# Gathering the third expert group's rows block by block, in a fused feed-forward, attention, feed-forward kernel

## The chip, the cores and the metric

The kernel runs on one core of one Trainium2 chip, in one launch. The metric is the device time of that launch in microseconds (us): 309.76 us, the median of three runs that lie between 309.47 and 310.27 us. The core has five engines, each with an instruction queue of its own that is worked off in order: TensorE (PE in the profile), VectorE (DVE), ScalarE (ACT), GpSimd (POOL) and SyncE (SP). They wait for each other through semaphores.

## The reference

The input is 4 x 512 = 2048 tokens of width 128. Two mixture-of-experts layers stand around one causal attention:

```
def ffn(x, router_w, w1, w2):            # E = 8 experts, H = 512, top 2
    probs = softmax(x @ router_w.T)
    topv, topi = top_k(probs, 2)
    topv = topv / (topv.sum(-1) + 1e-9)
    cw = (one_hot(topi, 8) * topv[..., None]).sum(1)
    h = gelu(einsum('td,edh->teh', x, w1))
    y = einsum('teh,ehd->ted', h, w2)
    return einsum('te,ted->td', cw, y)

x = x + 0.5 * ffn(layernorm(x))
x = x + attention(layernorm(x))          # causal, one head, width 128
x = x + 0.5 * ffn(layernorm(x))
```

Everything is computed in float32. Only the two chosen experts of a token need to be computed.

## The kernel before

The 2048 tokens are 16 tiles of 128, in two groups of 8 tiles (GROUPS = 2, GT = 8). Each group goes through each feed-forward layer as one "route": route 0 and 1 are groups 0 and 1 in the first layer, route 2 and 3 the same groups in the second. What follows calls the rows of route 2 the third group.

A route sorts the 2 x 1024 (token, expert) pairs into slots. A slot is a place in a list of 23 blocks of 128 (MAX_BLOCKS = 23), in which every block belongs to one expert. VectorE's `route(r)` makes `slot_of` (which slot each pair goes to), and `expert_at` (the expert of each block), with small matrix products on TensorE (`ranks`) in between. It is a generator: each `yield` ends a piece, and the caller puts the pieces between other work.

An expert phase then goes through 46 blocks (two groups) in steps. In step s TensorE transposes block s (`xT`), multiplies block s-2 by w1 (L1073) and block s-4 by w2 (L1085); ScalarE copies the expert's w1 and applies gelu; VectorE copies `xT` and the result `yb` out of PSUM; SyncE stores `yb` of block s-4. Four buffers rotate (UNROLL = 4, LAG = 4).

There are two ways in which a block's rows come into SBUF:

- Routes 0 and 1 (first expert phase): the normalised rows are written once to DRAM in token order (`xn_rows`). VectorE makes the inverse of the slot table from one-hot matrices (`slot_block`, `slot_row`, `in_block`, `block_rows16`, two of `at_row16`, L786 to L801), TensorE multiplies them (`rows`, L1046, 16 products of 23 columns), and VectorE copies the result to `row_in` (L814). GpSimd then gathers each block with one indirect DMA (`gather_in`, L476), 23 for a group.
- Route 2 (first half of the last expert phase): GpSimd scatters the normalised rows to their slots in a DRAM table `slots_in` with 16 indirect DMAs (`scatter(2)`, L488), one per tile and choice. All 16 must have landed before SyncE loads the first block from the table (L386, L332). The table has been filled with finite values beforehand (`fill_part`, L350). Route 3 does the same with the table `numbered_slots`, whose rows carry their final place as a last column (`scatter(3)`, also L488; the 23 loads wait at L391).

The queue of GpSimd in this part is: 8 tiles normalised, scatter(2), scatter(3), then for each block of the last group `store_final` (a scatter of `yb` to the final rows, L511) and, for four blocks of five, one of the 16 gathers that bring back the third group's results (L500). scatter(3) also waits for `slot_of` of route 3, which VectorE makes piece by piece beside the steps of the last phase.

Order of the work around the change: after the first expert phase come the gathers of its results, then attention over group 0 (`attend(0)`), the normalisation and routing of group 0 for the second layer (`route(2)`), attention over group 1 (`attend(1)`), and the last expert phase. On VectorE all of `route(2)` is done before `attend(1)`; `attend` makes a row maximum of each of 8 units (L903) three units ahead, and finishes a unit at L908 to L910. After it VectorE does four pieces (the inverse square roots of group 1 and the normalisation of four tiles, L705 to L732) before it copies the first `xT` of the last phase (L844). TensorE, ScalarE and SyncE run part of the last phase as hardware loops of four steps (`Fori`); the first phase is written out step by step.

## Time and profile before

| what | value |
|---|---|
| median of three runs | 309.76 us (309.47 to 310.27) |
| the profiled execution | 308.63 us, span 306.9 us |
| mean granted TensorE clock | 0.928 of full |
| PE busy | 242.5 us, 79% |
| DVE busy | 153.6 us, 50% |
| ACT busy | 143.5 us, 47% |
| POOL busy | 159.5 us, 52% |

The profile is of one execution; its span is from the first to the last instruction and leaves out 1.7 us of that execution's own time. Start times are counted from the start of the span. In the span the first expert phase ends at about 122 us, the first attention half runs from about 130 to 146 us, the second from 162 to 181 us, the last expert phase from 190 to 290 us, and the rest is the return of the last rows. A busy share is a mean over these stages, so the stage decides.

### The profile page before, as it was taken

To read this page: it belongs to the slowest core of one execution; us is meant where nothing else is said; L and a number is where in the kernel's file an instruction comes from. 1 tells how busy PE (TensorE), PEld (TensorE's weight loads), DVE (VectorE), ACT (ScalarE), POOL (GpSimd) and SP (SyncE) were. 2 spreads that over 40 slices of the span, in tenths; PEclk is the share of its full clock that TensorE was granted. 3 is DMA by queue.
4 is the path that set the end of the run, shared out by engine and by line. 5 is a ranking of instruction groups with operands and counts; after the bars stand their busy time and mean duration, and the time that the engine had idled before them with its cause. 6 is when DMAs were issued, how large, how long until landed. Compare 5 with 4: busy or idle time off the path is not lost.

```text
span 306.9 us, 6711 instructions
## 1 busy us (share of the span) xinstructions
PE 242.5 (79%) x1985; PEld 226.9 (74%) x1986; DVE 153.6 (50%) x675; ACT 143.5 (47%) x280; POOL 159.5 (52%) x187
## 2 busy tenths in 40 slices
PE   1503999999999999896786942999999999998200
PEld 1502899999999999655655632999999999997200
DVE  4789345832222466778967773375222223333225
ACT  4231745655656665453432520855655665556000
POOL 4805777147777750377272772004770067777740
PEclk9999999999999999999559895899999999999955
DMA  6980424525877331121000112113443223231225
GB/s 198 344 237 26 122 77 85 58 60 176 272 194 102 88 87 36 43 53 52 17 2 9 51 53 73 42 51 88 121 116 87 72 72 94 81 100 57 68 74 185
DMA packets 34254, 29.33 MB, mean 96 GB/s; under 512 B 4824, under 2 KB 29152, under 8 KB 34224
## 3 DMA queue, kind: packets, MB, share of 16 engines
q1 hardware_dynamic: 29312, 18.65, 20.3%
q0 software_dynamic: 4768, 9.78, 14.1%
q10 hardware_dynamic: 144, 0.52, 0.4%
q8 instruction: 16, 0.26, 0.3%
q14 instruction: 14, 0.11, 0.1%
HBM read 15.68 MB, written 13.26 MB: 94 GB/s over the span
## 4 chain that ended last, share of the span: by engine, by line
PE 55%; POOL 16%; issue 11%; DVE 9%; DMA 7%; ACT 1%; POOLq 1%; SPq 0%; DVEq 0%
PE bank L1073 23%; PE bank L1085 22%; POOL y_rows L500 7%; POOL slots_in L488 5%; PE bank L1064 3%; POOL final_rows L511 3%; PE bank L1030 2%; DVE xs L871 2%; PE bank L1014 1%; DMA xb_first<-xn_rows,row_in 1%; POOL xb_first L476 1%; PE bank L1107 1%; DVE xa L732 1%; DMA router_rows<-in_L_ffn_router_w 1%; DMA y_rows<-final_rows 1%
## 5 line engine op out<-in xcount | busy, mean ns | idle before, releaser
L1073 PE MATMUL bank<-xT,w_block 128*128 128x128 f32 x736 | 99.9, 280 | 0.0
L1085 PE MATMUL bank<-w_sb,act 128*128 x736 | 97.1, 275 | 1.5 <-DVE yb L857 1.3
L1073 PEld LDWEIGHTS bank<-xT,w_block 128*128 128x128 f32 x736 | 91.7, 196 | 0.6 <-issue 0.2
L1085 PEld LDWEIGHTS bank<-w_sb,act 128*128 128x128 f32 x736 | 89.4, 192 | 1.9 <-issue 1.9
L573 ACT ACTIVATE act<-bank 128x512 f32<-128x512 f32 x92 | 54.9, 597 | 59.4 <-PE bank L1073 59.0
L857 DVE COPY yb<-bank 128x128 f32<-128x128 f32 x92 | 26.7, 290 | 102.3 <-PE bank L1085 90.0
L567 ACT COPY w_block<-w_sb 128x512 f32 x92 | 56.4, 613 | 22.8 <-issue 22.4
L476 POOL DMA_INDIRECT xb_first<-xn_rows,row_in x46 | 43.7, 949 | 34.1 <-DVE row_in L814 20.3
L500 POOL DMA_INDIRECT y_rows<-slots_out,slot_of x48 | 46.3, 964 | 28.4 <-DMA slots_out<-yb 14.0
L511 POOL DMA_INDIRECT final_rows<-yb,row_of x23 | 22.2, 964 | 22.7 <-DVE row_of L847 15.9
L844 DVE COPY xT<-bank 128x128 f32<-128x128 f32 x92 | 26.0, 283 | 12.3 <-PE bank L1064 11.6
L488 POOL DMA_INDIRECT numbered_slots<-xn_numbered,slot_of x16 | 15.4, 963 | 28.8 <-DVE slot_of L782 24.2
L871 DVE SCALAR_TENSOR_TENSOR xs<-y_rows,gate,xs 128x128 f32<-128x128 f32 x64 | 18.2, 344 | 9.4 <-DMA y_rows<-final_rows 5.8
L488 POOL DMA_INDIRECT slots_in<-xn,slot_of x16 | 15.4, 965 | 11.1 <-DVE slot_of L782 6.6
L1064 PE MATMUL bank<-ident,xb_numbered 128*128 128x128 f32 x46 | 13.3, 290 | 9.7 <-DMA xb_numbered<-slots_in 9.5
L464 POOL TENSOR_SCALAR xn<-xs,moments,rstd 128x128 f32<-128x128 f32 x16 | 13.0, 821 | 10.7 <-DVE rstd L715 10.7
L1064 PE MATMUL bank<-ident,xb_first 128*128 128x128 f32 x46 | 13.4, 292 | 4.9 <-DMA xb_first<-xn_rows,row_in 4.8
L544 ACT COPY nT<-bank 128x512 f32<-128x512 f32 x12 | 6.9, 583 | 19.5 <-PE bank L1014 19.4
L591 ACT ACTIVATE probs<-bank,neg_max 128x128 f32<-128x128 f32 (+3 forms) x16 | 8.4, 526 | 15.1 <-DVE neg_max L903 15.1
L681 DVE BATCH_NORM_STATS2 stats<-xs 128x6 f32<-128x128 f32 x48 | 12.9, 278 | 4.5 <-DMA xs<-in_L_attn_x 4.0
L1064 PEld LDWEIGHTS bank<-ident,xb_numbered 128*128 128x128 f32 x46 | 6.9, 150 | 10.3 <-issue 9.9
L1143 PE MATMUL bank<-V,probs_T 128*128 128x128 f32 x80 | 12.6, 294 | 0.9 <-ACT probs_T L600 0.9
(124 smaller groups left out, 244.6 us busy)
## 6 DMA issues: line engine op xcount, KB each, us to landing
slots_out<-yb SPq DMA_DIRECT2D x69, 64.0 KB
w_sb<-in_L_ffn_w SPq DMA_DIRECT2D x8, 512.0 KB, 7.9
xb_numbered<-numbered_slots SPq DMA_DIRECT2D x23, 64.5 KB, 1.9
slots_in<-w_sb SPq DMA_DIRECT2D x4, 368.0 KB
xb_numbered<-slots_in SPq DMA_DIRECT2D x23, 64.0 KB, 1.9
numbered_slots<-numbered SPq DMA_DIRECT2D x3, 387.0 KB
xs<-in_L_attn_x SPq DMA_DIRECT2D x4, 256.0 KB, 4.0
out<-xs SPq DMA_DIRECT2D x8, 128.0 KB, 1.8
```

The source lines that it names most:

```text
L476: pool.indirect_dma_start(xb_first[:, b, :], None, xn_rows[g], bass.IndirectOffsetOnAxis(ap=row_in[g][:, b:b + 1], axis=0)).then_inc(x_fet ...
L488: pool.indirect_dma_start(here, bass.IndirectOffsetOnAxis(ap=slot_of[g][:, k, t:t + 1], axis=0), rows, None).then_inc(scattered[g], 16)
L500: pool.indirect_dma_start(y_rows[g][:, t, k, :], None, slots_out[g], bass.IndirectOffsetOnAxis(ap=slot_of[g][:, k, t:t + 1], axis=0)).then ...
L511: pool.indirect_dma_start(final_rows, bass.IndirectOffsetOnAxis(ap=row_of[:, b:b + 1], axis=0), yb[G % UNROLL][:], None).then_inc(final_st ...
L567: nc.scalar.copy(w1_block[k][:], w1_sb[:, bass.ds(offset[s - 1], H)]).then_inc(w1_copied, 1)
L573: nc.scalar.activation(act[k][:], h_ps[(c - 2) % 2][:], ACT.Gelu).then_inc(act_ready, 1)
L844: v.tensor_copy(xT[k][:], xT_ps[c % 2][:, 0:P]).then_inc(xT_copied, 1)
L857: v.tensor_copy(yb[k][:], y_ps[c3 % 2][:, 0:D]).then_inc(y_copied, 1)
L871: add = v.scalar_tensor_tensor(tile, y_rows[g][:, t, k, :], gate[g][:, k, t:t + 1], tile, ALU.mult, ALU.add)
L1064: nc.tensor.transpose(xT_ps[k][:, 0:P], tokens, ident[:]).then_inc(xT_ready, 1)
L1073: mm = nc.tensor.matmul(h_ps[k][:, q * P:(q + 1) * P], w1_block[c2 % UNROLL][:, q * P:(q + 1) * P], xT[c2 % UNROLL][:], start=True, stop=True)
L1085: mm = nc.tensor.matmul(y_ps[k][:, 0:D], act[c3 % UNROLL][:, q * P:(q + 1) * P], w2_sb[:, bass.ds(at + q * D, D)], start=(q == 0), stop=(q ...
```

## The change

The rows of the third group are no longer scattered into `slots_in` but gathered like those of the first two. The table `slots_in`, its filling, the 16 scatters and the 23 loads by SyncE are gone. In their place:

- VectorE makes the inverse table of route 2 as well. Its pieces are put into `attend(1)`, one after the finish of each unit: unit 0 `slot_block` to `block_rows16`, units 1 and 2 one `at_row16` each, unit 3 `past`, `expert_f` and `expert_at`, unit 4 `row_in`.
- TensorE makes the 16 products `rows(2)` behind unit 4's last product (THIRD_ROWS_AT_UNIT = 4).
- SyncE stores the normalised rows of group 0 to `xn_rows[0]`.
- GpSimd issues 23 gathers (`gather_in(2)`) where the 16 scatters were.
- The numbered table is filled four steps earlier in the first phase.
- The hardware loops of TensorE, ScalarE and SyncE in the last phase are written out.

```diff
-            def load(g, b, c, i):
...
-                here, source = (xb_numbered[k], numbered_slots) if last else (xb[k], slots_in)
-                sp.dma_start(here[:], source[bass.ds(b * P, P), :]).then_inc(x_loaded[k], 16)
...
+            for s in range(BLOCKS + LAG):
+                if s >= LAG:
+                    store(s - LAG)
+                if 0 <= s - FIRST_FILL < FILL_PARTS:
+                    fill_part(s - FIRST_FILL)
+            sp.wait_ge(xn_ready, 2 * GT)
+            sp.dma_start(xn_rows[0].rearrange("(p t) d -> p t d", p=P), xn[0][:]).then_inc(xn_stored[0], 16)
+            for s in range(BLOCKS):
+                if s == MAX_BLOCKS - UNROLL:
+                    sp.wait_ge(scattered, 16 * TOP * GT)
+                if s >= MAX_BLOCKS - UNROLL and s + UNROLL < BLOCKS:
+                    load_last(s + UNROLL - MAX_BLOCKS)
+                if LAG <= s < MAX_BLOCKS + LAG:
+                    store(BLOCKS + s - LAG)
...
+            def gather_in(r):
+                g = r % GROUPS
+                pool.wait_ge(xn_stored[g], 16 * (r // GROUPS + 1))
+                pool.wait_ge(rows_known, r + 1)
                 for b in range(MAX_BLOCKS):
-                    c = g * MAX_BLOCKS + b
+                    c = r * MAX_BLOCKS + b
                     if c >= UNROLL:
                         pool.wait_ge(x_fetched[c % UNROLL], 16 * (c // UNROLL))
-                    if g:
-                        pool.wait_ge(xT_ready, b + 1)
+                    if r:
+                        pool.wait_ge(xT_ready, c - MAX_BLOCKS + 1)
...
             normalise_rows(2)
-            pool.wait_ge(xn_ready, 2 * GT)
-            pool.wait_ge(slots_filled, 16 * FILL_PARTS)
-            scatter(2)
+            gather_in(2)
             pool.wait_ge(slots_numbered, 16 * FILL_PARTS)
             pool.wait_ge(second_copied, GT // 2)
-            scatter(3)
+            scatter_last()
...
             copy_values(1)
+            for _ in range(2):
+                next(pieces)
+            attend(1, lambda u: next(pieces, None))
             rest(pieces)
-            attend(1, lambda u: None)
...
                     mix(*units[u])
+                    if a and u == THIRD_ROWS_AT_UNIT:
+                        rows(2)
```

Lines of the kernel after are numbered 60 to 66 lower than those of before in this part. VectorE's queue before, from the end of `route(2)` into `attend(1)`; `expert_at` is the last result of the route, `neg_max` a unit's row maximum:

```order
L782 CAST slot_of<-slot_f 128x16
L804 TENSOR_TENSOR past<-block_no,last_block 1x161
L807 TENSOR_REDUCE expert_f<-past 1x23
L808 TENSOR_SCALAR expert_at<-expert_f 1x23
L903 TENSOR_REDUCE neg_max<-bank 128x1 x4
L908 RECIPROCAL row_inv<-row_sum 128x1
L910 SCALAR_TENSOR_TENSOR xs<-bank,row_inv,xs 128x128
L681 BN_STATS stats<-xs 128x6
```

The first two units end here and nothing of the route is left. The same place in VectorE's queue after:

```order
L716 CAST slot_of<-slot_f 128x16
L837 TENSOR_REDUCE neg_max<-bank 128x1 x4
L842 RECIPROCAL row_inv<-row_sum 128x1
L844 SCALAR_TENSOR_TENSOR xs<-bank,row_inv,xs 128x128
L721 TENSOR_SCALAR slot_block<-slot_of 128x16
L722 TENSOR_SCALAR slot_row<-slot_of 128x16
L724 TENSOR_TENSOR in_block<-any_block_no,slot_block 128x368
L727 TENSOR_TENSOR block_rows<-in_block,token_row 128x368
L615 BN_STATS stats<-xs 128x6
L837 TENSOR_REDUCE neg_max<-bank 128x1
```

The maxima now follow `slot_of` directly, and four instructions stand between unit 0's finish and the maximum of unit 4. GpSimd's queue before, from the gathers of the first phase's results to the first final store:

```order
L500 DMA y_rows<-slots_out,slot_of 128x128 x32
L464 TENSOR_SCALAR xn<-xs,moments,rstd 128x128 x8
L488 DMA slots_in<-xn,slot_of 2944x128 x16
L488 DMA numbered_slots<-xn_numbered,slot_of 2944x129 x16
L511 DMA final_rows<-yb,row_of 4992x128 x2
```

All but the last two lines lie before the last expert phase. GpSimd's queue after, at the same place:

```order
L436 DMA y_rows<-slots_out,slot_of 128x128 x32
L403 TENSOR_SCALAR xn<-xs,moments,rstd 128x128 x8
L416 DMA xb_first<-xn_rows,row_in 128x128 x23
L424 DMA numbered_slots<-xn_numbered,slot_of 2944x129 x16
L447 DMA final_rows<-yb,row_of 4992x128 x2
```

Twenty-three gathers stand in place of 16 scatters, ahead of the scatter of route 3.

## Rows read from the trace of the kernel before

**Rows 1.** The page: chain that ended last, share of the span by engine.
```profile
PE 55%; POOL 16%; issue 11%; DVE 9%; DMA 7%; ACT 1%; POOLq 1%; SPq 0%; DVEq 0%
```

**Rows 2.** Timeline: start us, us, engine, line, op, out<-in, count [idle before <-releaser]; POOL, first of the third group's 16 scatters.
```profile
166.09 1.07 POOL L488 DMA_INDIRECT slots_in<-xn,slot_of  x1 [6.55 <-DVE slot_of L782]
```

**Rows 3.** Timeline: PE and DVE where the last phase begins.
```profile
189.66 0.94 PE L1064 MATMUL bank<-ident,xb_numbered 128*128 128x128 f32 x2 [9.54 <-DMA xb_numbered<-slots_in]
190.15 0.29 DVE L844 COPY xT<-bank 128x128 f32<-128x128 f32 x1 [5.28 <-PE bank L1064]
```

**Rows 4.** Timeline: POOL and SP, route 3's scatters and first load.
```profile
210.33 1.04 POOL L488 DMA_INDIRECT numbered_slots<-xn_numbered,slot_of  x1 [24.23 <-DVE slot_of L782]
...
229.36 0.95 POOL L488 DMA_INDIRECT numbered_slots<-xn_numbered,slot_of  x1 [0.30 <-issue]
...
232.50 0.33 SPq L332 DMA_DIRECT2D xb_numbered<-numbered_slots  x1
```

**Rows 5.** Timeline: PE, transposes of blocks 22 and 23 of the last phase.
```profile
232.57 0.27 PE L1064 MATMUL bank<-ident,xb_numbered 128*128 128x128 f32 x1
...
234.47 0.32 PE L1064 MATMUL bank<-ident,xb_numbered 128*128 128x128 f32 x1
```

**Rows 6.** Timeline: POOL, the first final store and the last.
```profile
245.26 0.96 POOL L511 DMA_INDIRECT final_rows<-yb,row_of  x1 [14.94 <-DVE row_of L847]
...
294.99 0.96 POOL L511 DMA_INDIRECT final_rows<-yb,row_of  x1 [0.31 <-issue]
```

**Rows 7.** Timeline: DVE in the second attention half and just behind it.
```profile
165.15 0.31 DVE L804 TENSOR_TENSOR past<-block_no,last_block 1x161 f32<-1x161 f32 x1
166.04 0.82 DVE L903 TENSOR_REDUCE neg_max<-bank 128x1 f32<-128x128 f32 x3
...
175.00 0.69 DVE L903 TENSOR_REDUCE neg_max<-bank 128x1 f32<-128x512 f32 x1
...
180.23 0.35 DVE L910 SCALAR_TENSOR_TENSOR xs<-bank,row_inv,xs 128x128 f32<-128x128 f32 x1
...
183.66 1.21 DVE L732 TENSOR_SCALAR xn_numbered<-xs,moments,rstd 128x128 f32<-128x128 f32 x4
```

**Rows 8.** Windows: us, busy (count), clock, DMA share, GB/s of DVE; first half, second half.
```profile
130.67:138.62 7.95, 6.07 (x23) 1.00 0.21 52
166.04:175.00 8.96, 6.05 (x23) 0.81 0.13 44
```

**Rows 9.** Timeline: DVE, the inverse table of route 1.
```profile
55.16 0.17 DVE L787 TENSOR_SCALAR slot_block<-slot_of 128x16 int32<-128x16 int32 x1
...
56.72 0.29 DVE L844 COPY xT<-bank 128x128 f32<-128x128 f32 x1
...
57.12 1.21 DVE L798 TENSOR_TENSOR at_row<-col_no,slot_row 128x1024 f16<-128x1024 f32 x1
58.25 0.28 DVE L844 COPY xT<-bank 128x128 f32<-128x128 f32 x1
...
63.34 0.17 DVE L814 CAST row_in<-bank 128x23 int32<-128x23 f32 x1
```

**Rows 10.** Timeline: POOL, the 23 gathers of group 1 and the instruction behind.
```profile
64.25 0.94 POOL L476 DMA_INDIRECT xb_first<-xn_rows,row_in  x1 [9.70 <-DVE row_in L814]
...
93.39 0.95 POOL L500 DMA_INDIRECT y_rows<-slots_out,slot_of  x1 [0.30 <-issue]
```

**Rows 11.** Timeline: PE, the 16 products of one inverse table.
```profile
24.06 0.61 PE L1049 MATMUL bank<-block_rows,at_row 128*128 128x23 f16 x16 [6.43 <-DVE at_row L798]
```

**Rows 12.** Timeline: PE, two steps of the written-out first phase.
```profile
114.84 0.27 PE L1064 MATMUL bank<-ident,xb_first 128*128 128x128 f32 x1
...
116.74 0.27 PE L1064 MATMUL bank<-ident,xb_first 128*128 128x128 f32 x1
```

**Rows 13.** Timeline: PE, first transpose of the second attention half's probabilities.
```profile
166.88 0.33 PE L1133 MATMUL bank<-ident,probs 128*128 128x128 f32 x1 [3.00 <-ACT probs L591]
```

**Rows 14.** Windows of PE: us, busy (count), clock, DMA share, GB/s.
```profile
194.00:196.00 2.00, 2.00 (x15) 0.82 0.13 32
```

More of the change, by code:

```diff
@@ L123, in macaron @@
         at_row16 = sb("at_row16", [P, TOP * GT, P], F16)
-        row_in = [sb(f"row_in{g}", [P, MAX_BLOCKS], I32) for g in range(GROUPS)]
+        row_in = [sb(f"row_in{r}", [P, MAX_BLOCKS], I32) for r in range(GROUPS + 1)]
         past = sb("past", [1, MAX_BLOCKS, E - 1])
@@ L181, in macaron @@
         final_loaded = [sem(f"final_loaded{q}") for q in range(GT // 2)]
-        scattered = [sem(f"scattered{g}") for g in range(GROUPS)]
+        scattered = sem("scattered")
         gathered = [[sem(f"gathered{g}_{t}") for t in range(GT)] for g in range(GROUPS)]
@@ L245, in macaron, with uses, run_steps, steps @@
         RSTD_OF_ROWS = {0: 1, 2: 4}
+        THIRD_ROWS_AT_UNIT = 4
         FINAL_PACE = 5
         LAST_GROUP = 2 * BLOCKS - MAX_BLOCKS
-        ALONE = 0
-        def nth(c, i):
-            return c + UNROLL * i
-        def uses(c, i):
-            return c // UNROLL + 1 + i
-        def run_steps(eng, m, step, table=None, head=HEAD, middle=MIDDLE, beside=None, at_switch=None):
+        def uses(c):
+            return c // UNROLL + 1
+        def run_steps(eng, m, step, table=None, beside=None, at_switch=None):
             base = m * BLOCKS
-            def steps(first, n, i):
-                more = []
+            def steps(first, n):
+                offset = {}
                 if table:
@@ L275, in steps, with in_chunks @@
                     if offsets:
-                        eng.load(offsets, expert_at[0:1, bass.ds(b0 + UNROLL * i, b1 - b0)])
-                    more = [{b: eng.snap(reg, min_val=0, max_val=(E - 1) * H)
-                             for b, reg in zip(range(b0, b1), offsets)}]
+                        eng.load(offsets, expert_at[0:1, b0:b1])
+                    offset = {b: eng.snap(reg, min_val=0, max_val=(E - 1) * H)
+                              for b, reg in zip(range(b0, b1), offsets)}
                 for s in range(first, first + n):
                     last = s - BLOCKS if first >= BLOCKS else -1
-                    step([L for L in range(LAG + 1) if last < L <= s], base + s, s, i, *more)
-                    if beside and i is ALONE:
+                    step([L for L in range(LAG + 1) if last < L <= s], base + s, s, offset)
+                    if beside:
                         beside(s)
-            def alone(first, end):
+            def in_chunks(first, end):
                 for s in range(first, end, UNROLL):
-                    steps(s, min(UNROLL, end - s), ALONE)
-            def loop(first, end):
-                if first < end:
-                    with eng.Fori(0, (end - first) // UNROLL) as i:
-                        steps(first, UNROLL, i)
-            alone(0, head)
-            loop(head, MAX_BLOCKS)
+                    steps(s, min(UNROLL, end - s))
+            in_chunks(0, MAX_BLOCKS)
             if at_switch:
                 at_switch()
-            alone(MAX_BLOCKS, MAX_BLOCKS + middle)
-            loop(MAX_BLOCKS + middle, BLOCKS)
-            alone(BLOCKS, BLOCKS + LAG)
+            in_chunks(MAX_BLOCKS, BLOCKS)
+            in_chunks(BLOCKS, BLOCKS + LAG)
         @block.sync
@@ new lines, in fill_part @@
+            def fill_part(q):
+                if q == 0:
+                    sp.wait_ge(numbered_set, TOP + 2)
+                first, end = q * MAX_BLOCKS // FILL_PARTS, (q + 1) * MAX_BLOCKS // FILL_PARTS
+                table = numbered_slots.rearrange("(p n) d -> p n d", p=P)
+                sp.dma_start(table[:, first:end, :], numbered[:, first:end, :]).then_inc(slots_numbered, 16)
+            for s in range(BLOCKS + LAG):
[3 more added lines that the diff above has]
+                    fill_part(s - FIRST_FILL)
@@ L1024, in logits @@
                     pe.wait_ge(routed, r)
-                    pe.wait_ge(rows_known, min(r, GROUPS))
+                    pe.wait_ge(rows_known, r)
                 for h in range(2):
@@ L1044, in ranks, with rows @@
                 mm.then_inc(ranked, 1)
-            def rows(g):
-                pe.wait_ge(one_hots, TOP * (g + 1))
+            def rows(r):
+                pe.wait_ge(one_hots, TOP * (r + 1))
                 for j in range(TOP * GT):
```

145 lines of the change are left out of this document (43 added, 102 removed).

## The prediction

> **What bounds the kernel now.** I read the chain that ended last by engine first [rows 1], then the timeline of GpSimd through the last third, then TensorE and VectorE at the places where GpSimd is waited for. TensorE holds 55% of the chain, but GpSimd 16%, and the 16% lie around the change.
>
> The last third is one relay. GpSimd's 16 scatters of the third group begin at 166.09 [rows 2]. Only when the last has landed can a block be loaded, so TensorE, idle for 9.54 us, transposes the first block at 189.66, and VectorE copies it at 190.15 [rows 3]. Meanwhile GpSimd waits again, 24.23 us, for route 3's slots: the scatters of route 3 run from 210.33 to 229.36. SyncE issues the first numbered load at 232.50, 3.14 us behind the start of the last scatter [rows 4], and block 23 is transposed at 234.47, 1.97 us later [rows 5]. A step takes 234.47 - 232.57 = 1.90, so TensorE's own pace brings it there at the same moment: **two chains meet at block 23 without slack**, and the later one will decide. Behind it comes the first final store at 245.26; from there GpSimd issues 23 final stores and 16 gathers, and the last starts at 294.99 [rows 6]. 295.95 - 245.26 = 50.7 us for 39 DMAs is 1.30 each, against a duration of 0.96 and the idle 0.30 in front: GpSimd is full, and the end stands 61.6 us behind the first final store. So the question is only when block 23 can be transposed.
>
> **The change, chain 1: GpSimd.** First the time of the row table.
>
> - The slots are known as before. `past` to `expert_at`, 165.15 to 166.04, move behind the maxima [rows 7], so attention starts 0.89 earlier, at 165.15.
> - In the first attention half, with nothing beside it up to there, the first maximum and the eighth unit's lie 7.95 us apart; VectorE is busy for 6.07 of them. In the second half it took 8.96, busy for 6.05, at a mean clock of 0.81 [rows 8]: the difference of 1.0 is TensorE at half clock.
> - Put in between are, from route 1's table [rows 9]: `slot_block` to `block_rows` 56.72 - 55.16 = 1.56; two `at_row` at 58.25 - 57.12 = 1.13 each; and `past` to `expert_at`, 0.89. Sum 4.71 us. VectorE's idle share of the first half, 7.95 - 6.07 = 1.88, takes some of it; the part before the first unit's finish can't, as the pieces come behind it. I take 1.3, and the bounds are 0 and 1.88. The eighth maximum then starts at 165.15 + 7.95 + 4.71 - 1.3 = 176.5 (bounds 175.9 and 177.8), against 175.00 before.
> - `row_in` follows that maximum, a reciprocal and unit 4's finish: about 1.1 us behind it, at 177.6. TensorE's 16 products take 0.61 [rows 11], start when unit 4's last product ends, at about 177.0 by the same order of work, and are just hidden.
> - GpSimd's first gather started at 64.25, 0.91 behind `row_in` at 63.34 [rows 9, 10]. So here at 178.5 to 178.6.
> - 23 gathers and the turn to the next instruction took 93.39 - 64.25 = 29.14 [rows 10]. The scatters of route 3 can start at **207.7**, against 210.33: **2.6 us earlier**. Their 16 issues and the way to the load (19.03 + 3.14 + 1.97) stay.
>
> The store of the normalised rows that the gathers read is issued when GpSimd has normalised, at 166.09 - 6.55 = 159.5 [rows 2]; no row shows this store from SyncE's queue, but it has 19 us and an empty queue. If that cover were gone, its landing would be added one to one.
>
> **Chain 2: VectorE and TensorE.** The last maximum at 176.5 instead of 175.00 puts the last finish at 180.23 + 1.5 = 181.8. VectorE then does its four pieces, which end at 183.66 + 1.21 = 184.87 before [rows 7] and were hidden in the wait for the scatters; now at 186.4, and only then can it copy the first `xT`. The first gathered block is there before: even with the 3.14 + 1.97 us that lie between the last scatter and a transpose it would be at 183.7. So the last phase starts not 8 us earlier, as the end of the attention would let it, but at 186.4 against 190.15 [rows 3]: **3.7 us earlier**. Route 3's slots and TensorE's pace move with it: slots early enough for 207.7, block 23 by pace at 230.8, by GpSimd at 231.9. TensorE will wait there for 1.1 to 2 us. What is late next is GpSimd: the removed stall comes back in small.
>
> **The rest.** Removed: four filling stores, 23 loads by SyncE, all beside a TensorE whose steps take 1.90 [rows 12]; nothing. The numbered table is filled earlier; nothing. Loops written out: a looped step takes 1.90 [rows 5], a written-out one 116.74 - 114.84 = 1.90 [rows 12]; nothing, bounds -0.3 and +0.3. SyncE waits for the scatters with the stores of blocks 15 to 18 behind it, as before; the copy of block 19 needs the first of them only behind block 23's transpose, so nobody is held longer. `logits(3)` waits for a `row_in` long made.
>
> The Trainium skill (Runtime: NRT & Kernel Launch, Instruction fetch mechanics) has it that a taken branch can break the sequential prefetch and stall the engine. By that, writing out would give something on top of the sum; by the two equal step times it gives nothing, and I go by these.
>
> **Sum.** min(2.6, 3.7) = 2.6 us earlier at block 23, and everything behind moves along. Span 306.9 - 2.6 = 304.3; the profiled execution 308.63 - 2.6 = 306.0. That execution lay 1.1 under the median of the runs, so the median goes from 309.76 to **307.2**. Within this case the table's time moves the result one to one: 306.0 (all of chain 2's 3.7) to 308.7.
>
> **Rivals.**
>
> - *The clock falls at block 23.* An idle TensorE lost its clock before: after 3.00 us of idleness up to 166.88 [rows 13] the mean of 0.81 over 8.96 us means 8.96 x 0.19 x 2 = 3.4 us at half clock [rows 8]; after 9.54 us, half clock until about 194.7 (0.82 over 194 to 196, [rows 14]), 5.0 us. Half of such a stretch is lost: 1.7 to 2.5 us. For it: the last phase may start faster than before (TensorE idles only from the end of attention at about 182 to the normalised tiles at about 185), which makes the wait at block 23 longer, up to 3 us. Against: 1.1 to 2 us is shorter than either idle stretch. It would give 309.76 - 2.6 + (1.7 to 2.5) = 308.9 to 309.7, no change that can be told. The Trainium skill (TensorE: Matmul & The Clock Gate, Part 1: The HAM clock gate) says that idleness brings the 1.2 GHz level back and that activity must win 2.4 GHz again; the rows agree.
> - *The table comes too late (slower).* One mechanism: TensorE at half clock through the whole attention half. In the trace 3.4 us of half clock cost 1.0; some 12 us would cost 3.5. Then `row_in` is at 181.1, GpSimd starts at 182.0, route 3's scatters at 211.2, 0.9 later than before, and the copy of the first `xT` at 189.9 is no help: 310.7. It decides from a gather start of 210.33 - 29.14 = 181.2. For it: the half has less TensorE work per us than before, since VectorE stretches it. Against: the idleness ahead of it shrinks by 0.89 to about 2.1 us, and with VectorE as the bound TensorE's clock matters less.
> - *GpSimd is not what is waited for:* if the 23 gathers go quicker than in the first phase, chain 2 alone decides, with 3.7: 306.0.
>
> **How the numbers follow.** Forecast 0.64; clock at block 23 0.16; table too late 0.12; chain 2 alone 0.08. A measurement of this kernel can tell 0.3%, 0.93 us, from no change. Faster: the forecast's case but for its slow edge, and chain 2, 0.70. Same: the clock case and that edge, 0.17. Slower: 0.13, the table case and a clock case at its worst. The range reaches from chain 2's 306.0, with a little for the run's own spread, to the end of the clock case: 305.8 to 309.8; the forecast's own is 306.0 to 308.7.
>
> **What would show it.** `row_in` at 177 to 178.5 and GpSimd's first gather within 1.1 us behind; 23 gathers in 29.1 us; the scatter of route 3 right behind, released by nothing but its own queue, at 207 to 208.5; the first copy of `xT` in the last phase at 186 to 187; a wait of TensorE at the first numbered block for a DMA; the first final store at about 242.7. Wrong would be: a gather start past 181; a granted clock of half behind block 23; a TensorE that finds block 23 ready.

## The result, and the profile after

| what | before | after |
|---|---|---|
| median of 10 runs each | 309.80 us (308.32 to 310.96) | 305.45 us (304.18 to 306.68) |
| ratio | | 0.9859 (0.9833 to 0.9885) |
| the profiled execution, its span | 308.63, 306.9 us | 304.86, 303.1 us |
| mean granted TensorE clock | 0.928 | 0.944 |

The kernel became faster by 4.4 us (3.6 to 5.2), not by the 2.6 that the prediction put down: the direction was right, and the time fell 0.35 us below the range. The two profiled executions lie 3.8 us apart.

The page of the changed kernel, beside [rows 1]: first span, then busy time, then the chain that ended last by engine.

```profile
span 303.1 us, 6583 instructions
...
PE 242.9 (80%) x2001; PEld 227.3 (75%) x2001; DVE 156.6 (52%) x682; ACT 143.5 (47%) x279; POOL 166.2 (55%) x194
...
PE 46%; POOL 17%; issue 15%; DVE 13%; DMA 6%; ACT 1%; POOLq 1%; SPq 0%; DVEq 0%; ACTq 0%
```

PE's share of the chain fell from 55% to 46%, since the chain now runs over VectorE's table and GpSimd's gathers instead of TensorE's steps. The shares say that the path has changed, not by how much.

Next the timeline of the changed kernel, in the prediction's order. Columns: start us, us, engine, line, operation, out<-in, count [idle before <-what ended it].

```profile
165.04 0.17 DVE L716 CAST slot_of<-slot_f 128x16 int32<-128x16 f32 x1
165.12 0.81 DVE L837 TENSOR_REDUCE neg_max<-bank 128x1 f32<-128x128 f32 x3
...
168.09 0.16 DVE L721 TENSOR_SCALAR slot_block<-slot_of 128x16 int32<-128x16 int32 x1
...
170.77 1.21 DVE L732 TENSOR_TENSOR at_row<-col_no,slot_row 128x1024 f16<-128x1024 f32 x1
...
176.70 0.66 DVE L837 TENSOR_REDUCE neg_max<-bank 128x1 f32<-128x512 f32 x1
...
177.76 0.18 DVE L748 CAST row_in<-bank 128x23 int32<-128x23 f32 x1
...
178.68 1.03 POOL L416 DMA_INDIRECT xb_first<-xn_rows,row_in  x1 [18.51 <-issue]
...
181.91 0.35 DVE L844 SCALAR_TENSOR_TENSOR xs<-bank,row_inv,xs 128x128 f32<-128x128 f32 x1
...
186.53 0.28 DVE L778 COPY xT<-bank 128x128 f32<-128x128 f32 x1
...
206.23 0.94 POOL L416 DMA_INDIRECT xb_first<-xn_rows,row_in  x1 [0.30 <-issue]
207.48 1.01 POOL L424 DMA_INDIRECT numbered_slots<-xn_numbered,slot_of  x1 [0.30 <-issue]
...
226.64 0.96 POOL L424 DMA_INDIRECT numbered_slots<-xn_numbered,slot_of  x1 [0.30 <-issue]
...
228.18 0.27 PE L1001 MATMUL bank<-ident,xb_first 128*128 128x128 f32 x1
...
228.96 0.32 SPq L307 DMA_DIRECT2D xb_numbered<-numbered_slots  x1
...
230.72 0.33 PE L1001 MATMUL bank<-ident,xb_numbered 128*128 128x128 f32 x1 [0.48 <-DMA xb_numbered<-numbered_slots]
...
241.52 0.96 POOL L447 DMA_INDIRECT final_rows<-yb,row_of  x1 [13.92 <-DVE row_of L781]
...
290.99 0.97 POOL L447 DMA_INDIRECT final_rows<-yb,row_of  x1 [0.30 <-issue]
```

The reader is to see here a relay that runs almost as forecast up to the scatters. The eighth maximum is at 176.70 (forecast 176.5), `row_in` at 177.76 (177.6), the first gather 0.92 behind it, the last finish at 181.91 (181.8), the first `xT` at 186.53 (186.4). The scatters of route 3 come right behind the 23rd gather, released by GpSimd's own queue. TensorE finds block 23 missing and waits 0.48. Block 23 is transposed at 230.72 instead of 234.47 [rows 5], 3.75 earlier, and the last DMA starts 4.00 earlier [rows 6].

Set against the forecast of 2.63 (210.33 - 207.7), the 3.75 comes out term by term:

| term | forecast | trace | gives |
|---|---|---|---|
| first gather | 178.56 | 178.68 | -0.12 |
| 23 gathers and the turn | 29.14 | 207.48 - 178.68 = 28.80 | +0.34 |
| first to last scatter | 19.03 | 226.64 - 207.48 = 19.16 | -0.13 |
| last scatter to the load's issue | 3.14 | 228.96 - 226.64 = 2.32 | **+0.82** |
| load's issue to the transpose | 1.97 | 230.72 - 228.96 = 1.76 | +0.21 |

2.63 + 1.12 = 3.75. The 1.97 of the last row was no hand-over: before, TensorE came to block 23 at its own pace. So one question stays: why a landing that the change doesn't touch took 0.82 less.

### The profile page after: what moved, and what is told of

Same layout as the page of the kernel before. It is cut to its first block, busy times and chain, and to the rows that moved or that the text cites. A ratio compares the mean times of both kernels' runs of the same rounds, so it can differ in the third digit from the quotient of the medians.

```text
span 303.1 us, 6583 instructions
## 1 busy us (share of the span) xinstructions
PE 242.9 (80%) x2001; PEld 227.3 (75%) x2001; DVE 156.6 (52%) x682; ACT 143.5 (47%) x279; POOL 166.2 (55%) x194
## 4 chain that ended last, share of the span: by engine, by line
PE 46%; POOL 17%; issue 15%; DVE 13%; DMA 6%; ACT 1%; POOLq 1%; SPq 0%; DVEq 0%; ACTq 0%
PE bank L1010 19%; PE bank L1022 18%; POOL y_rows L436 7%; POOL numbered_slots L424 5%; POOL xb_first L416 3%; PE bank L1001 3%; POOL final_rows L447 2%; PE bank L966 2%; DVE xs L805 2%; DVE at_row L732 2%; PE bank L950 1%; PE bank L1080 1%; PE bank L1044 1%; DMA y_rows<-final_rows 1%; DMA router_rows<-in_L_ffn_router_w 1%
## 5 line engine op out<-in xcount | busy, mean ns | idle before, releaser
L416 POOL DMA_INDIRECT xb_first<-xn_rows,row_in x69 | 65.5, 949 | 59.9 <-issue 47.2
L1010 PEld LDWEIGHTS bank<-xT,w_block 128*128 128x128 f32 x736 | 93.0, 198 | 0.0
L1001 PE MATMUL bank<-ident,xb_first 128*128 128x128 f32 x69 | 20.0, 291 | 5.7 <-DMA xb_first<-xn_rows,row_in 5.2
L1001 PEld LDWEIGHTS bank<-ident,xb_first 128*128 128x128 f32 x69 | 10.4, 151 | 6.7 <-issue 4.9
L1080 PEld LDWEIGHTS bank<-V,probs_T 128*128 128x128 f32 x80 | 10.5, 198 | 4.4 <-ACT probs_T L534 4.4
L1060 PE MATMUL bank<-nT,QT 128*128 128x128 f32 (+3 forms) x32 | 12.0, 473 | 0.0
```

The lines of the kernel that those rows point to most:

```text
L416: pool.indirect_dma_start(xb_first[:, b, :], None, xn_rows[g], bass.IndirectOffsetOnAxis(ap=row_in[r][:, b:b + 1], axis=0)).then_inc(x_fet ...
L1001: nc.tensor.transpose(xT_ps[k][:, 0:P], tokens, ident[:]).then_inc(xT_ready, 1)
L1010: mm = nc.tensor.matmul(h_ps[k][:, q * P:(q + 1) * P], w1_block[c2 % UNROLL][:, q * P:(q + 1) * P], xT[c2 % UNROLL][:], start=True, stop=True)
L1080: mm = nc.tensor.matmul(unit_ps(i, h)[:, 0:D], probs_T[h][:, j * P:(j + 1) * P], V[h][:, j, :], start=(j == 0), stop=(j == i))
```

## The experiments

A span depends on where the first third ends: in the profiles of kernels that share everything up to there, `slot_of` of route 2 lies anywhere between 164.48 and 166.30. So events are compared by their distance from the start of that instruction (165.07 in before, 165.04 in after). Every later figure called "behind slot_of" is such a distance. In us:

| kernel | first gather | first xT | first scatter | last scatter | first numbered load (gap) | block 23 (idle of TensorE just before it) | first final store | end |
|---|---|---|---|---|---|---|---|---|
| before | - | 25.08 | 45.26 | 64.29 | 67.43 (3.14) | 69.40 | 80.19 | 141.83 |
| loops_out | - | 24.90 | 44.98 | 64.04 | 67.17 (3.13) | 69.14 | 79.94 | 141.52 |
| before_pages26 | - | 24.91 | 45.41 | 64.46 | 66.75 (2.29) | 69.54 (0) | 80.28 | 141.92 |
| after | 13.64 | 21.49 | 42.44 | 61.60 | 63.92 (2.32) | 65.68 (0.48) | 76.48 | 138.06 |
| after_again | 13.34 | 21.19 | 42.26 | 61.47 | 63.81 (2.34) | 65.65 (0.52) | 76.44 | 138.00 |
| after_pages60 | 13.56 | 21.40 | 42.42 | 61.59 | 63.90 (2.31) | 65.71 (0.32) | 76.51 | 138.23 |
| after_pages105 | 13.34 | 21.19 | 42.13 | 61.30 | 64.30 (3.00) | 66.23 (0.57) | 77.02 | 138.66 |
| fill_back | 13.35 | 21.20 | 42.24 | 61.44 | 63.81 (2.37) | 65.83 (0.1) | 76.62 | 138.80 |
| loads_back | 13.35 | 21.19 | 42.19 | 61.35 | 63.67 (2.32) | 65.44 (0.37) | 76.24 | 137.73 |
| late_gathers | 14.78 | 21.18 | 43.73 | 62.92 | 65.25 (2.33) | 67.10 (1.66) | 77.90 | 139.39 |
| pieces_later | 13.34 | 17.36 | 42.26 | 61.43 | 63.74 (2.31) | 65.68 (1.29) | 76.47 | 138.22 |
| rows_unit3 | 11.10 | 20.31 | 40.05 | 59.23 | 61.56 (2.33) | 64.04 (0) | 74.77 | 136.13 |
| unit3_pieces | 11.11 | 16.67 | 40.20 | 59.42 | 61.73 (2.31) | 63.63 (1.05) | 74.43 | 135.85 |

And the times, each against before on the same chip and measured together with it:

| kernel | median us (runs) | before | ratio |
|---|---|---|---|
| after_again | 305.82 (6) | 310.05 (21) | 0.9874 (0.9848 to 0.9900) |
| loops_out | 309.50 (12) | 310.05 | 1.0000 (0.9973 to 1.0026) |
| fill_back | 306.04 (6) | 310.05 | 0.9875 (0.9846 to 0.9903) |
| late_gathers | 307.52 (10) | 310.05 | 0.9924 (0.9892 to 0.9956) |
| rows_unit3 | 302.74 (6) | 310.08 (11) | 0.9784 (0.9757 to 0.9812) |
| pieces_later | 304.92 (6) | 310.08 | 0.9846 (0.9819 to 0.9873) |
| unit3_pieces | 302.70 (5) | 310.08 | 0.9765 (0.9740 to 0.9790) |
| loads_back | 305.06 (5) | 310.08 | 0.9833 (0.9808 to 0.9858) |
| before_pages26 | 309.62 (10) | 309.84 (13) | 0.9985 (0.9958 to 1.0011) |
| after_pages60 | 305.29 (4) | 309.84 | 0.9867 (0.9820 to 0.9914) |
| after_pages105 | 306.33 (4) | 309.84 | 0.9900 (0.9853 to 0.9946) |

### The changed kernel once more

No edit; it measures how far two profiles of one kernel agree.

> The changed kernel once more, as the reference for the others. If the profiled pair showed the typical case, its span difference of 3.8 us comes back, within 3.3 to 4.9 us below the kernel before. Theory (GpSimd's queue decides): the first transpose of a numbered block waits for its load, and the last scatter of route 3 is followed by the load's issue after about 2.3 us. Rival (a slow last landing in the kernel before was chance): the difference here is nearer to 2.9.

Block 23 came at 65.65 behind slot_of against 65.68, the gap at the load was 2.34 against 2.32, and the ratio is 0.9874 where it was 0.9859. **What follows:** the 2.3 us are no accident of one execution, and distances from slot_of repeat to some 0.3 us at the early events and 0.1 us at the later ones.

### The loops of before written out, and nothing else

The kernel before with the change's last part alone.

```diff
@@ the stepper of TensorE and ScalarE
-                if first < end:
-                    with eng.Fori(0, (end - first) // UNROLL) as i:
-                        steps(first, UNROLL, i)
+                alone(first, end)
@@ SyncE's last phase
-                steps(0, HEAD)
-                loop(HEAD, MAX_BLOCKS - UNROLL)
+                steps(0, MAX_BLOCKS - UNROLL)
...
-                steps(MAX_BLOCKS - UNROLL, MAX_BLOCKS + MIDDLE)
-                loop(MAX_BLOCKS + MIDDLE, BLOCKS - UNROLL)
-                steps(BLOCKS - UNROLL, BLOCKS + LAG)
+                steps(MAX_BLOCKS - UNROLL, BLOCKS + LAG)
```

> The kernel before, only with the hardware loops of the last phase written out on TensorE, ScalarE and SyncE. Theory: 0 within 0.5 us of the kernel before. Rival (the loops' branches or their registers cost, and a good part of the 4.35 us is theirs): 1 us or more faster, with SyncE issuing the first numbered load 2.3 instead of 3.1 us behind the last scatter's start.

The ratio is 1.0000 (0.9973 to 1.0026), and every event of the last third stands within about 0.3 us of before. The gap at the first numbered load is still long. From the timeline of this kernel, GpSimd's last scatter and SyncE's first load:

```profile
229.32 0.96 POOL L483 DMA_INDIRECT numbered_slots<-xn_numbered,slot_of  x1 [0.30 <-issue]
...
232.45 0.32 SPq L330 DMA_DIRECT2D xb_numbered<-numbered_slots  x1
```

**What follows:** writing out is worth nothing, and the missing 0.8 us doesn't come from it.

### The fills of the removed table put back

```diff
+            def fill_again(q):
+                ...
+                sp.dma_start(flat[:, part], w1_sb[:, part]).then_inc(filled_again, 16)
...
                 if 0 <= s - FIRST_FILL < FILL_PARTS:
-                    fill_part(s - FIRST_FILL)
+                    fill_again(s - FIRST_FILL)
+                if FILL_PARTS <= s - FIRST_FILL < 2 * FILL_PARTS:
+                    fill_part(s - FIRST_FILL - FILL_PARTS)
```

> The changed kernel, with the four filling stores of slots_in back in the first phase and the numbered fill four steps later again. Theory: the fills cost the first phase at most 0.2 us, so within 0.4 us of the changed kernel. Rival (removed traffic is where the gain beyond 2.6 us came from): 1 us or more slower than the changed kernel.

0.9875 against 0.9874 for the changed kernel measured beside it; the gap at the load is 2.37. Blocks 22 and 23 in the timeline of this kernel:

```profile
229.46 0.27 PE L1012 MATMUL bank<-ident,xb_first 128*128 128x128 f32 x1
...
231.63 0.33 PE L1012 MATMUL bank<-ident,xb_numbered 128*128 128x128 f32 x1
```

The step between them takes 2.17 instead of 1.90, so the load holds TensorE up here too, by 0.3 against its pace; the timeline prints no idle time this short. The end comes 0.8 later in this profile, 0.6 of it behind the last final store, which the medians, 306.04 and 305.82, don't bear out. **What follows:** the four stores cost nothing that can be measured, as forecast, and the numbered table's earlier filling has nothing to do with the gap.

### GpSimd made later on purpose

If GpSimd's chain decides block 23, delaying its gathers must move the end one to one; if TensorE's pace does, it must not.

```diff
                 pool.wait_ge(rows_known, r + 1)
+                if r == 2:
+                    for n in range(LATE):
+                        pool.tensor_scalar(idle_out[:, n, :], ident[:], 1.0, 0.5, ALU.subtract, ALU.mult)
```

> The changed kernel, with three GpSimd operations of about 0.8 us each between the row table and the third group's first gather. Theory (GpSimd's queue decides at block 23): the operations' 2.4 us come through one to one, 2.4 us slower than the changed kernel, and TensorE waits about 3 us for block 23 instead of 0.5; if its clock falls there, up to 2 us more. Rival (VectorE and TensorE decide): 0.5 us or less slower.

The timeline of this kernel, the three added operations, the first gather and block 23:

```profile
177.27 1.87 POOL L414 TENSOR_SCALAR idle_out<-ident 128x128 f32<-128x128 f32 x3 [18.29 <-DVE row_in L753]
179.29 1.03 POOL L421 DMA_INDIRECT xb_first<-xn_rows,row_in  x1 [0.15 <-issue]
...
231.61 0.33 PE L1006 MATMUL bank<-ident,xb_numbered 128*128 128x128 f32 x1 [1.66 <-DMA xb_numbered<-numbered_slots]
```

The three took 1.87 us together, less than was expected of them, and pushed the gathers back by 1.44 (14.78 against 13.34). Block 23 came 1.45 later, its wait grew from 0.52 to 1.66, the first final store came 1.46 later and the end 1.39. The medians, 307.52 and 305.82, differ by 1.7 us, but they don't size the delay: the ten runs fall into two groups, five from 305.6 to 306.8 and five from 308.2 to 309.1, and the median lies between them. The profile is of the lower group, which as a whole is no slower than after_again. What adds some 3 us in the upper one is open, and a clock lost at block 23, for which the expectation allowed, is neither shown nor excluded there. **What follows:** counted from slot_of in the profile, GpSimd's chain from `row_in` to the last scatter sets the end after the change, one to one.

### The 23 loads of the removed table put back

A rival for the 0.8 us: before, SyncE's 23 loads of 64 KB ran in the last phase and could have been in the scatters' way. Here as many loads of the same size go to a buffer that nobody reads.

```diff
+            def load_again(s):
+                sp.wait_ge(xT_ready, BLOCKS + s + 1)
+                if s >= UNROLL:
+                    sp.wait_ge(loaded_again[s % UNROLL], 16 * (s // UNROLL))
+                sp.dma_start(unused[s % UNROLL][:], x_blocks[s % TILES]).then_inc(loaded_again[s % UNROLL], 16)
...
+                if s < MAX_BLOCKS - UNROLL:
+                    load_again(s)
```

> The changed kernel, with 19 loads of 64 KB by SyncE beside the last phase's first 19 steps into buffers that nobody reads (they stand for the loads that the change removed; source is the input). In the kernel before and in it with the loops written out the load's issue came 3.14 and 3.13 us behind the last scatter's start, in three runs of the changed kind 2.32 to 2.37. Theory (the traffic of these loads makes the last scatter's landing late): 3.1 us here, and 0.6 to 1 us slower than the changed kernel. Rival (something else in SyncE's queue or the scatters' table): 2.3 us and no difference.

From the timeline of this kernel, the last scatter and the first load:

```profile
227.42 0.97 POOL L436 DMA_INDIRECT numbered_slots<-xn_numbered,slot_of  x1 [0.30 <-issue]
...
229.74 0.33 SPq L309 DMA_DIRECT2D xb_numbered<-numbered_slots  x1
```

The gap is 2.32 again, block 23 at 65.44. 19 of the 23 loads are put back, the ones ahead of the wait for the scatters. **What follows:** this rival falls; the traffic that went isn't what made the landing quicker.

### A page of instructions that falls in or out of the landing

What is left was found in the DMA view. Instructions come in over a queue of their own (q8) in packets of 16 KB, called pages here, one every 10 to 14 us in the last phase. That they are TensorE's instructions is inferred: products added to TensorE move them, as is seen below. The view of the kernel before in the quarter of a microsecond from 229.50, where columns are queue: packets, MB, share of the 16 engines:

```profile
q0 software_dynamic: 12, 0.05, 57.0%
q8 instruction: 1, 0.02, 34.5%
```

The last scatter's issue began at 229.36 [rows 4]. The q0 packets in this quarter are those of the scatter before it, whose issue began 1.26 earlier; the last scatter's own follow some 1.5 us behind its start, from 230.9. The page is long enough to matter there: 34.5% of 16 engines over 0.25 us is 1.38 us of one engine, so begun at 229.7 it lasts until 231.1.

Its effect on the last scatter is in the same view. 1.8 to 2.3 us behind the last scatter's start, in before (231.16 to 231.66):

```profile
DMA packets 8, 0.00 MB, mean 8 GB/s; under 512 B 7, under 2 KB 7, under 8 KB 8
q0 software_dynamic: 8, 0.00, 4.7%
```

And in after (228.44 to 228.94):

```profile
DMA packets 7, 0.00 MB, mean 0 GB/s; under 512 B 7, under 2 KB 7, under 8 KB 7
q0 software_dynamic: 7, 0.00, 0.8%
```

A scatter's 66 KB go as 16 packets of some 4 KB. In after all 16 are through by then and only small ones are left; in before one of the 16 is still to come, and it starts at 231.5. In loops_out a page falls at 230.4, 1.1 behind the last scatter's start, and the gap is 3.13. In the changed kernel the nearest pages fall at 224.7 and 236.8, clear of the landing, and the gap is 2.32. To see whether this is more than a coincidence, the page was moved by hand. Small products of TensorE in the first third, into a bank that is written anew behind them, shift where the pages break:

```diff
             ranks(0)
+            for _ in range(26):     # 105 and 60 in the kernels made from the changed one
+                nc.tensor.matmul(bank[1][:, 0:E], before16[:], ones16[:, 0:E], start=True, stop=True,
+                                 skip_group_check=True)
             rows(0)
```

> The kernel before, with 26 tiny products (results unused) on TensorE in its idle time before the first expert phase. They move every later 16 KB instruction fetch of TensorE some 2.4 us earlier: the one that lay at 229.5 us, on the last scatter of route 3, then lies at about 227. Theory (that fetch holds one DMA engine and makes the last landing late): the first numbered load is issued 2.3 us behind the last scatter's start, not 3.14; the time stays (TensorE's own pace brings block 23 no earlier), within 0.7 us. Rival: 3.1 us as before.

> The changed kernel, with 105 such products: a fetch that lay 10.1 us behind the last scatter's start now lies 0.5 us behind it. Theory: the load is issued 3.1 us behind the last scatter's start instead of 2.3, TensorE waits about 1.3 us at block 23, block 23 comes 0.8 us later against the third route's slots, 66.4 to 66.6 us behind them instead of 65.7. Rival: 2.3 us and 65.7.

> Control for the other two: 60 such products in the changed kernel, which puts the fetch 4.6 us behind the last scatter, where nothing waits for it. Expected 2.3 us to the load and block 23 65.7 us behind the third route's slots, by the theory and by its rival; the products themselves may warm TensorE's clock at the start and take up to 1 us off the time in all three kernels.

In the kernel before with 26 products the page moves out, to 228.8, not as far as was expected; from its timeline the last scatter, the first load, and the transposes of blocks 22 and 23:

```profile
230.24 0.96 POOL L488 DMA_INDIRECT numbered_slots<-xn_numbered,slot_of  x1 [0.30 <-issue]
...
232.53 0.33 SPq L332 DMA_DIRECT2D xb_numbered<-numbered_slots  x1
...
233.43 0.27 PE L1064 MATMUL bank<-ident,xb_numbered 128*128 128x128 f32 x1
...
235.32 0.27 PE L1064 MATMUL bank<-ident,xb_numbered 128*128 128x128 f32 x1
```

The page now comes 1.4 ahead of the last scatter's start, and the gap shrinks from 3.14 to 2.29. Yet block 23 comes no earlier: it follows block 22 by 235.32 - 233.43 = 1.89, the ordinary step, and the ratio is 0.9985 (0.9958 to 1.0011).

In the changed kernel with 105 products the page moves in. The DMA view of this kernel in the quarter from 226.50:

```profile
q8 instruction: 1, 0.02, 34.0%
q0 software_dynamic: 15, 0.00, 3.2%
```

And its timeline, the last scatter, the first load and block 23:

```profile
226.04 0.97 POOL L424 DMA_INDIRECT numbered_slots<-xn_numbered,slot_of  x1 [0.30 <-issue]
...
229.04 0.32 SPq L307 DMA_DIRECT2D xb_numbered<-numbered_slots  x1
...
230.97 0.33 PE L1001 MATMUL bank<-ident,xb_numbered 128*128 128x128 f32 x1 [0.57 <-DMA xb_numbered<-numbered_slots]
```

The page comes 0.6 behind the last scatter's start and the gap grows from 2.32 to 3.00. Block 23 is at 66.23 instead of 65.65 to 65.71, and the end at 138.66 instead of 138.00 to 138.23. TensorE's wait was forecast at 1.3 and was 0.57, because TensorE itself came some 0.5 later than in the changed kernel. With 60 products the page falls at 232.9, the gap stays 2.31, and all is as in the changed kernel. The medians, 306.33 and 305.29, stand the right way round, but their intervals overlap.

**What follows:** the 0.7 to 0.8 us come and go with the page, whichever kernel it is and however many products are added. Of the 13 profiles three have a page between the start of the last scatter and the first load, and these three have the long gap; in rows_unit3 one falls 0.5 ahead of that start, and the gap is 2.33. The same three, and only they, have a packet of some 4 KB in the stretch from 1.8 to 2.3 us behind the last scatter's start (q0 at 4.7, 7.1 and 7.0% there, against 0.7 to 1.0% in the ten others). In loops_out and after_pages105 this packet starts when the page ends: a page begun at 230.4 takes 0.93 and the packet starts at 231.3; one begun at 226.6 takes 1.36 and the packet starts at 228.0. In before, the page's end at 231.1 is where a late packet of the scatter before begins, and the last scatter's late one starts at 231.5. So one of the last scatter's 16 packets is late by the page, and SyncE's load waits for all of them; that this packet and the page share one DMA engine is inferred from the times, as the view names no engine. The page was an accident of before, and as TensorE's pace decided there, it cost nothing: it only hid that GpSimd's chain had 0.8 to 1.0 us to spare.

The Trainium skill (Runtime: NRT & Kernel Launch, Instruction fetch mechanics) says that the sequencer drives its own DMA queue and fetches blocks of 16 KiB ahead, at a cost that is mostly hidden. The packets agree in size, and the steps around the pages at 218.8, 229.7 and 241.8 in before take 1.9 us like the others; the cost that shows here falls on another queue's transfer.

### The table one unit earlier, the four pieces later

Two chains meet at block 23, so each was shortened alone and then both. First the table: one piece earlier in the attention half, and `row_in` ahead of `past` to `expert_at`.

```diff
-        THIRD_ROWS_AT_UNIT = 4
+        THIRD_ROWS_AT_UNIT = 3
...
+                if r == 2:
+                    dve.wait_ge(rows_written, r + 1)
+                    v.tensor_copy(row_in[r][:], row_ps).then_inc(rows_known, 1)
+                    yield
```

> The changed kernel, with the row table finished one unit earlier: the products rows(2) behind unit 3 of the second attention half, row_in at unit 3's finish, past to expert_at at unit 4's. The gathers start about 2.2 us earlier. Theory (at block 23 GpSimd's queue and TensorE's pace are 0.5 us apart, GpSimd the later; the pace follows VectorE's end of the attention): GpSimd's scatters then wait for route 3's slots or start up to 2.2 us earlier, TensorE no longer waits at block 23, and the whole is 0.5 us faster than the changed kernel (0 to 0.8). Rival (GpSimd alone decides): 2.2 us faster.

Then VectorE's pieces, taken from in front of the first `xT` into the first steps, and with them TensorE's transposes, logits and ranks of route 3 one step later:

```diff
-        TRANSPOSES_BESIDE = 1
-        LOGITS_BESIDE = 4
-        RANKS_BESIDE = 7
+        TRANSPOSES_BESIDE = 2
+        LOGITS_BESIDE = 5
+        RANKS_BESIDE = 8
...
-            for _ in range(4):
-                next(pieces)
...
                 if s < MAX_BLOCKS:
                     next(pieces, None)
+                    if s < 3:
+                        next(pieces, None)
```

> The changed kernel, with VectorE's four pieces behind the attention (inverse square roots and the first half of the normalisation) moved into the first steps of the last phase, and TensorE's transposes, logits and ranks of route 3 one step later. The first copy of xT comes right behind the attention, nearly 4 us earlier. Theory: TensorE reaches block 23 up to 3 us earlier and waits there for GpSimd, whose queue is as before: within 0.5 us of the changed kernel, a wait at block 23 of 2 to 4 us, and up to 2 us slower if the clock falls there. Rival (the start of the last phase decides): 2 to 3 us faster.

> Both of the two edits before in one kernel: table one unit earlier, and VectorE's pieces in the first steps. Theory (two chains meet at block 23, each alone moves little): the two together give 1.5 to 2.5 us less than the changed kernel, more than the sum of the single ones. Rival (one chain decides alone): as much as the better of the two.

Block 23 in the timelines of the three, rows_unit3, pieces_later and unit3_pieces:

```profile
228.61 0.27 PE L1006 MATMUL bank<-ident,xb_numbered 128*128 128x128 f32 x1
```

```profile
230.16 0.33 PE L1001 MATMUL bank<-ident,xb_numbered 128*128 128x128 f32 x1 [1.29 <-DMA xb_numbered<-numbered_slots]
```

```profile
228.98 0.33 PE L1006 MATMUL bank<-ident,xb_numbered 128*128 128x128 f32 x1 [1.05 <-DMA xb_numbered<-numbered_slots]
```

With the table earlier, gathers and scatters start 2.2 earlier (11.10 and 40.05 against 13.34 and 42.26), but block 23 only 1.6: TensorE no longer waits, its pace decides. With the pieces later alone, the first `xT` comes 3.8 earlier and block 23 no earlier (65.68). The wait grows to 1.29, less than the 2 to 4 us that were expected: TensorE is ready for block 23 only 0.7 earlier, and where the other 3 us go was not followed. With both, the wait is back (1.05) and block 23 another 0.4 earlier, at 63.63. I had expected 0.5 us of rows_unit3, because I had held TensorE's pace to be just ahead of GpSimd's chain. It gave 1.9 us in its profile and 2.2 to 2.3 in the medians beside pieces_later and loads_back, as much as the rival (GpSimd alone decides) had said, though not by it, since TensorE doesn't wait: the pace moved too, with the first `xT` 0.9 earlier.

**What follows:** after the change the two chains lie 0.1 to 0.6 us apart, GpSimd's behind. unit3_pieces beats both kernels: 302.70 us, 0.9765 (0.9740 to 0.9790) of before, 7.4 us less; rows_unit3 (302.74) can't be told from it by time. So the forecast that both together give more than the sum of the single ones isn't borne out by the times, which are those of its rival; what the second edit adds on top of the first is the 0.4 us at block 23 of one profile.

## Why the prediction was wrong, point by point

**Two chains meet at block 23 without slack.** True of the profiled execution, and misleading. before_pages26 shows TensorE at its own pace there with GpSimd's chain early: its load is issued at 66.75, and 1.8 to 2.0 later the block could be transposed, at 68.5 to 68.8, against the pace's 69.54. Chain 1 thus had 0.8 to 1.0 of slack, eaten in the profile by a page of instructions.

**Chain 1 up to the scatters.** The table cost what was put down: 4.71 less 1.3 gave 176.5, the trace 176.70; `row_in` and the first gather were 0.16 and 0.12 off. The forecast has no term for a clock that falls in this half. In after it fell for 3.4 us, and from the first to the eighth maximum it took 11.58, against 11.36 forecast; in after_again it didn't fall, and the same stretch took 11.28. The 3.4 us at half clock thus cost some 0.3 us here; the prediction had read 1.0 us for as much off the kernel before, and built the price of the rival of a table too late on it. The 23 gathers took 28.80 instead of 29.14, 1.25 each.

**"Their 16 issues and the way to the load (19.03 + 3.14 + 1.97) stay."** This is the step that failed. The 19.03 stayed (19.16). The 3.14 became 2.32 and the 1.97 became 1.76. I had taken a wait of one profiled execution for a property of the scatters. The prediction never asked what else was on the DMA engines at 229.5, and gave this term no bounds. It is 0.82 + 0.21 of the 1.12 us that were missed at block 23. The 1.97, too, was no property of the load: it is the time until TensorE's own pace brought it to block 23.

**Chain 2.** The first `xT` at 186.53 against 186.4, 3.6 earlier than before. By its pace TensorE was ready at 230.72 - 0.48 = 230.24; the forecast had 230.8. The 22 steps from the first `xT` to block 22 took 41.65 instead of 42.42. The clock accounts for the size of it. Windows of PE in before and then after, columns us, busy (count), clock, DMA share, GB/s, where the last phase begins:

```profile
189.66:194.66 5.00, 4.98 (x22) 0.50 0.23 65
...
186.00:188.00 2.00, 1.85 (x10) 0.80 0.26 55
188.00:190.00 2.00, 2.00 (x11) 0.50 0.21 55
190.00:192.00 2.00, 2.00 (x17) 0.85 0.25 66
```

Work runs at half clock for 5.0 us before and for 0.8 + 2.0 + 0.6 = 3.4 us after; half of the difference is 0.8 us. The prediction had named this quicker start under its clock rival, but left it out of the sum. The wait was forecast at 1.1 to 2 us and was 0.48, since the block came 1.2 sooner than the 231.9 forecast.

**The sum, min(2.6, 3.7).** The form was right, and the profiles of late_gathers and pieces_later show it: what is added to chain 1 appears in full, what is taken from chain 2 doesn't. Both terms were too small: the trace has 3.75 for chain 1 and, by TensorE's readiness, 234.47 - 230.24 = 4.2 for chain 2, and the smaller one is what block 23 gained. The first final store came 3.74 earlier (245.26 and 241.52), the forecast having 242.7.

**From the execution to the median.** 3.75 to 3.8 us are explained. The medians differ by 4.4 (3.6 to 5.2), and after_again by 4.2. The profiled execution of before lay 1.2 under its median and that of after 0.6, which is the remaining half microsecond; it lies inside the interval and isn't settled.

**Nothing for loops, fills and loads.** Right within what the runs can tell: loops_out 1.0000, fill_back as after_again, loads_back (19 of the 23) no later than the changed kernel.

**The rivals.** The clock did not fall at block 23. The windows of PE in the changed kernel, with columns us, busy (count), clock, DMA share, GB/s; the first is behind block 23, the others stand in the second attention half:

```profile
230.00:232.00 2.00, 1.52 (x14) 1.00 0.58 137
...
166.00:168.00 2.00, 2.00 (x8) 0.68 0.00 0
168.00:170.00 2.00, 2.00 (x8) 0.50 0.00 0
170.00:172.00 2.00, 1.61 (x10) 0.97 0.00 0
```

So the clock did fall in the attention half, as the rival of a table too late supposes, but for 3.4 us and not for all of it. The table was not late: the gathers started 2.5 us ahead of the point of 181.2 from which it would have cost anything. "Chain 2 alone" came nearest in time (3.7), but not in mechanism, as TensorE waited for GpSimd.

**The range.** Its lower end, 305.8, was the execution's gain by chain 2 and 0.2 for the spread. The runs of one kernel spread over more than 2 us (304.18 to 306.68). With the 0.8 us of the gap unbounded and the quicker start of the last phase left out as well, the end was too near.

## What to carry to other kernels

Where a term of a sum is a wait that ended on a DMA, look in the DMA view at what else was on the engines at that moment, instruction pages included, and compare the same hand-over elsewhere before calling it constant. Two chains that meet "without slack" in one profile may be 1 us apart in the next; delay one (late_gathers) or shorten each alone (rows_unit3, pieces_later) to learn which one sets the end, and look at how the runs are spread before a median is taken for the delay. Compare profiles from the last common event, not from the span's start, and take a second profile of the same kernel before a fallen clock is laid to the change.

## What the runs showed of the hardware

- Where a 16 KB page of TensorE's instructions was fetched 0.4, 1.1 and 0.6 us behind the start of the last indirect scatter's issue (before, loops_out, after_pages105), the dependent load was issued 3.14, 3.13 and 3.00 us behind that start, against 2.29 to 2.37 in ten profiles without. One 4 KB packet of the scatter is late in these three.
- TensorE idled for 2.1 us ahead of the second attention half, against 3.00 before [rows 13], and after that its clock fell in some profiles and not in others of the same stretch of code. The rows and a window in the changed kernel, in which it fell, and in after_again, the same kernel, in which it didn't:

```profile
165.95 0.33 PE L1070 MATMUL bank<-ident,probs 128*128 128x128 f32 x1 [2.10 <-ACT probs L525]
...
167.21 0.33 PE L1070 MATMUL bank<-ident,probs 128*128 128x128 f32 x1 [2.11 <-ACT probs L525]
167.00:169.00 2.00, 1.77 (x9) 1.00 0.00 0
```

  By the windows of the changed kernel further up, 0.68, 0.50 and 0.97 of 2 us each make 1.28 + 2.00 + 0.12 = 3.4 us at the 1.2 GHz level, as much as before. It fell in after, after_pages60, late_gathers and rows_unit3, and stayed at 2.4 GHz in the other six profiles of the changed kernel and its variants; all ten have 2.10 or 2.11 us of idleness there. The first gather comes at 13.64 and 13.56 behind slot_of in after and after_pages60, and at 13.34 or 13.35 in the five profiles with the same table in which the clock stayed. No profile shows a fallen clock behind the waits of 0.3 to 1.7 us at block 23.
- Three operations of GpSimd on 128x128 took 1.87 us together, 0.62 each.
